# Attention with transposed q by head pairs, operands assembled by DMA, and per-batch work placed between heads

### Which function is being tuned?

```python
x = x + attention(layernorm(x)); x = x + ffn(layernorm(x)); x = x + ssm(layernorm(x)); x = x + ffn(layernorm(x))

def attention(x):                                  # x: 4 x 512 x 256
    q = (x @ Wq).reshape(4, 512, 16, 80);  q_nope, q_rope = q[..., :16], q[..., 16:]
    kv = ((x @ Wdkv) @ Wukv).reshape(4, 512, 16, 32);  k_nope, v = kv[..., :16], kv[..., 16:]
    q_rope, k_rope = apply_rope(q_rope), apply_rope(x @ Wkr)     # u * cos + rotate_half(u) * sin
    scores = (einsum('bqhd,bkhd->bhqk', q_nope, k_nope) + einsum('bqhd,bkd->bhqk', q_rope, k_rope)) / sqrt(80)
    attn = softmax(where(causal, scores, -1e9), axis=-1)
    return einsum('bhqk,bkhd->bqhd', attn, v).reshape(4, 512, 256) @ Wo
```

### What was edited?

The q projection is made transposed: two heads' rotary rows come out as 128 partitions by 512 tokens, and a second projection with the halves of the weights swapped gives the rotated operand. VectorE multiplies both by the transposed tables, GpSimd adds them, ScalarE and GpSimd make the halves. DMAs put the halves into the score operands Q, KA and KB, where high, low and plain rows stand one above the other, so that a score tile takes two products and the mask instead of three and the mask. The per-head splits, transposes and PSUM copies of q and k are gone. The sums of the probabilities come from a column of ones beside v, not from the exponentials' accumulator. The work that belongs to a batch is cut into jobs, and one job stands between the heads of another batch; only the first batch's jobs precede the heads, and only the last batch's output follows them. All 64 heads are unrolled, as one pipeline. The expert weights go in 32 pieces, both halves made by GpSimd, one piece in two heads.

```diff
-PIECES = 8
+PIECES = 4
...
+    QK = DR + 3 * DH
     with ExitStack() as ctx:
         t = Tensors(nc, ctx, "att")
-
-        QR = t.sb("QR", [P, TB, NH + 1, HD])
-        rot = t.sb("rot", [P, 2, NH + 1, DR])
+        Q, KB = t.sb("Q", [P, NH, 2, S], F16), t.sb("KB", [P, NH, S], F16)
+        KA, krl = t.sb("KA", [P, 2, S], F16), t.sb("krl", [DR, S], F16)
+        turned, rope = t.sb("turned", [P, 2, 2, S]), t.sb("rope", [P, 2, S])
+        pair = t.sb("pair", [P, 2, 2, S], F16)
+        qnh, qnl, knh, knl = (t.sb(n, [P, 2, S], F16) for n in ("qnh", "qnl", "knh", "knl"))
...
+        START = [("qn", 0), ("lat", 0), ("kn", 0), ("kr", 0), ("pair", 0), ("pair", 1), ("v", 0)]
+        def job_at(g):
+            b, h = divmod(g, NH)
+            if h % 2 == 0:
+                pr = g // 2 + 2
+                return ("pair", pr) if pr < NPR else None
+            name = {1: "oT", 3: "op", 5: "lat", 7: "qn", 9: "kn", 11: "kr", 13: "v"}.get(h)
+            n = b - 1 if h < 5 else b + 1
+            return (name, n) if name and 0 <= n < B else None
...
+        def moved_by(pr):
+            return 16 * 4 * (pr // 2 + 1)
...
+            def store(n):
+                e, q = divmod(n, PIECES)
+                sp.wait_ge(piece_low, n + 1)
+                sp.dma_start(split_w[e, :, :].rearrange("p (x n) -> p x n", x=2)[:, :, q * PIECE:(q + 1) * PIECE],
+                             halves[:, n % 2, :, :]).then_inc(piece_out[n % 2], 16)
+            def put_nope(job):
+                what, b = job
+                wait_drained(sp, job)
+                if b:
+                    sp.wait_ge(nope_in[1], HALF_IN * b)
+                for x, part in enumerate((qnh, qnl) if what == "qn" else (knh, knl)):
+                    sp.dma_start(nope[what == "kn", x, :, :].rearrange("(t p) n -> p t n", p=P), part[:, :, :]).then_inc(nope_out[what], 16)
+            def get_nope(job, half):
+                what, b = job
+                heads = slice(half * NH // 2, (half + 1) * NH // 2)
+                if b:
+                    sp.wait_ge(score_ready, 3 * (b * NH - NH // 2 * (1 - half)))
+                sp.wait_ge(nope_out[what], 32 * (b + 1))
+                for r, x in enumerate((0, 0, 1) if what == "qn" else (0, 1, 0)):
+                    rows = slice(DR + r * DH, DR + (r + 1) * DH)
+                    to = Q[rows, heads, 1, :] if what == "qn" else KB[rows, heads, :]
+                    sp.dma_start(to, nope[what == "kn", x, half * P:(half + 1) * P, :].rearrange("(h d) n -> d h n", d=DH)
+                                 ).then_inc(nope_in[half], 16)
+            def get_keys(b, half):
+                heads = slice(half * NH // 2, (half + 1) * NH // 2)
+                sp.wait_ge(rope_low, turn["kr", b] + 1)
+                sp.dma_start(KB[0:DR, heads, :], krl[:, :].unsqueeze(1).broadcast_to([DR, NH // 2, S])).then_inc(nope_in[half], 16)
+            def assemble(pr):
+                p = pr % (NH // 2)
+                if pr >= NH // 2:
+                    sp.wait_ge(score_ready, 3 * (2 * pr + 2 - NH))
+                sp.wait_ge(rope_high, turn["pair", pr] + 1)
+                for x in range(2):
+                    rows = slice(x * DR, (x + 1) * DR)
+                    sp.dma_start(Q[0:DR, 2 * p + x, :, :], pair[rows, pr % 2, 0, :].unsqueeze(1).broadcast_to([DR, 2, S])
+                                 ).then_inc(moved[pr % 2], 16)
+                sp.wait_ge(rope_low, turn["pair", pr] + 1)
+                for x in range(2):
+                    rows = slice(x * DR, (x + 1) * DR)
+                    sp.dma_start(Q[DR:2 * DR, 2 * p + x, 0, :], pair[rows, pr % 2, 1, :]).then_inc(moved[pr % 2], 16)
...
+            for g in range(NG):
+                b, h = divmod(g, NH)
+                if g % 2 == 0 and g >= 2 and g // 2 + 1 < NPR:
+                    assemble(g // 2 + 1)
...
+                if g % 2:
+                    n = g // 2
+                    store(n)
+                    if n + 2 < NE * PIECES:
+                        load(n + 2)
...
+            def project(out, wh, wl, at, width, b):
+                tok = slice(b * S, (b + 1) * S)
                 for k in range(KD):
-                    tok = ds(b * S, S)
-                    ins = product3(pe, bank[0][0:LAT, :], (wdh[:, k, :], wdl[:, k, :]), (XTh[:, k, tok], XTl[:, k, tok]),
+                    ins = product3(pe, out, (wh[:, k, at:at + width], wl[:, k, at:at + width]), (XTh[:, k, tok], XTl[:, k, tok]),
                                    k == 0, k == KD - 1)
-                ins.then_inc(lat_ready, 1)
+                return ins
...
+                if what == "pair":
+                    ins = project(bank[0][:, :], wrh, wrl, n % (NH // 2) * P, P, n // (NH // 2))
...
+                if what == "pair":
+                    ins = project(bank[1][:, :], wth, wtl, n % (NH // 2) * P, P, n // (NH // 2))
...
+            def scores(g, u):
+                b, h = divmod(g, NH)
+                if u == 0 and g % 2 == 0:
+                    pe.wait_ge(moved[g // 2 % 2], moved_by(g // 2))
+                    pe.wait_ge(rope_high, turn["kr", b] + 1)
+                    pe.wait_ge(nope_in[h // (NH // 2)], HALF_IN * (b + 1))
+                if g >= 1:
+                    pe.wait_ge(prob_ready, 3 * (g - 1) + u + 1)
+                bk, tiles = units[u]
+                for i, at in tiles:
+                    n, q = (i + 1) * P, slice(i * P, (i + 1) * P)
+                    out = bank[bk][:, at:at + n]
+                    pe.matmul(out, Q[:, h, 0, q], KA[:, b % 2, 0:n], start=True, stop=False)
+                    pe.matmul(out, Q[0:QK, h, 1, q], KB[0:QK, h, 0:n], start=False, stop=False)
+                    ins = pe.matmul(out[:, n - P:n], identb[:, :], upper_neg[:, :], start=False, stop=True)
+                ins.then_inc(score_ready, 1)
...
+            for job in START:
+                first_half(job)
+                second_half(job)
+            for u in range(3):
+                scores(0, u)
+            for g in range(NG):
+                job, more = job_at(g), g + 1 < NG
+                transpose_probs(g, 0)
+                transpose_probs(g, 1)
+                if more:
+                    scores(g + 1, 0)
+                first_half(job)
+                if g >= 1:
+                    weigh_values(g - 1)
+                if more:
+                    scores(g + 1, 1)
+                transpose_probs(g, 2)
+                if more:
+                    scores(g + 1, 2)
+                second_half(job)
+            weigh_values(NG - 1)
+            for job in (("oT", B - 1), ("op", B - 1)):
+                first_half(job)
+                second_half(job)
...
+            def probs(g, u):
+                bk, tiles = units[u]
+                act.wait_ge(max_ready, 3 * g + u + 1)
+                for i, at in tiles:
+                    n = (i + 1) * P
+                    ins = act.activation(prob[:, g % 2, p_at[i]:p_at[i] + n], bank[bk][:, at:at + n], ACT.Exp,
+                                         bias=nmax[:, g % 2, i:i + 1])
+                ins.then_inc(prob_ready, 1)
...
+            def high_rope(job):
+                what, n = job
+                if what not in ("pair", "kr"):
+                    return
+                r = turn[job]
+                act.wait_ge(summed, r + 1)
+                if what == "kr":
+                    ins = act.activation(KA[:, n % 2, :], rope[:, r % 2, :], ACT.Copy)
+                else:
+                    if n >= 2:
+                        act.wait_ge(moved[n % 2], moved_by(n - 2))
+                    ins = act.activation(pair[:, n % 2, 0, :], rope[:, r % 2, :], ACT.Copy)
+                ins.then_inc(rope_high, 1)
...
+            def outputs(g):
+                at = g % 2 * P
+                return bank[7][:, at:at + TB * (DH + 1)].rearrange("p (i d) -> p i d", d=DH + 1)
+            def invert_sums(g):
+                dve.wait_ge(out_ready, g + 1)
+                dve.reciprocal(rinv[:, :].unsqueeze(2), outputs(g)[:, :, DH:DH + 1]).then_inc(inverted, 1)
+            def normalise(g):
+                b, h = divmod(g, NH)
+                dve.wait_ge(inverted, g + 1)
+                dve.tensor_tensor(O[:, b % 2, :, h * DH:(h + 1) * DH], outputs(g)[:, :, 0:DH],
+                                  rinv[:, :].unsqueeze(2).broadcast_to([P, TB, DH]), ALU.mult).then_inc(out_copied, 1)
...
+                if what in ("pair", "kr"):
+                    r, table = turn[job], sinT if x else cosT
+                    if r >= 2:
+                        dve.wait_ge(summed, r - 1)
+                    to = turned[:, r % 2, x, :]
+                    if what == "kr":
+                        ins = dve.scalar_tensor_tensor(to, bank[x][:, :], ATT_SCALE, table[:, :], ALU.mult, ALU.mult)
+                    else:
+                        ins = dve.tensor_tensor(to, bank[x][:, :], table[:, :], ALU.mult)
...
+                low_probs(g, 0)
+                if more:
```

(301 more changed lines are left out.)

419 lines of the change are left out of this document (87 added, 332 removed).

### Where does the old version spend its time?

One profiled execution on the slowest core, in us unless ns is written; L12 is line 12 of the kernel. 1 busy time (PEld: TensorE's weight loads), 2 busy tenths in 40 slices (PEclk: granted clock), 3 DMA queues, 4 the chain that ended last, 5 costly groups with the idle time before them and its releaser, 6 DMA issues. The chain is left out here.

```text
span 1877.5 us, 44355 instructions
## 1 busy us (share of the span) xinstructions
PE 1483.6 (79%) x13322; PEld 1199.2 (64%) x13323; DVE 1299.5 (69%) x2350; ACT 710.2 (38%) x1849; POOL 732.4 (39%) x825
## 2 busy tenths in 40 slices
PE   3698697795983799997256689888988964999993
PEld 2475474673772699996123367777777752899982
DVE  5696796795877455553876599798898956555554
ACT  2385484582763233332245612222221222333330
POOL 0552552543530333331005366566564621333320
PEclk9798798897985899998578889999999975999997
DMA  3031131230226711111300000000000016511114
GB/s 98 26 104 51 47 103 28 67 103 8 91 76 203 269 45 48 50 47 42 116 0 12 12 1 1 1 1 0 0 0 0 0 68 214 207 50 45 47 40 149
DMA packets 80062, 116.06 MB, mean 62 GB/s; under 512 B 28866, under 2 KB 62915, under 8 KB 77699
## 3 DMA queue, kind: packets, MB, share of 16 engines
q1 hardware_dynamic: 69058, 89.09, 14.6%
q0 software_dynamic: 8832, 24.13, 4.3%
q10 hardware_dynamic: 2112, 2.10, 0.3%
HBM read 79.64 MB, written 35.13 MB: 61 GB/s over the span
## 5 line engine op out<-in xcount | busy, mean ns | idle before, releaser
L1928 DVE TENSOR_TENSOR_SCAN ssm_L<-ssm_bank,ssmh_identf 128x512 f32<-128x512 f32 x256 | 300.6, 1208 | 19.1 <-PE ssm_bank L1762 18.2
L1822 PEld LDWEIGHTS ssm_Y<-ssm_GL,ssmh_windows 128*128 128x128 f32 x2048 | 263.3, 194 | 58.5 <-issue 49.4
L1822 PE MATMUL ssm_Y<-ssm_GL,ssmh_windows 128*128 128x128 f32 x2048 | 283.5, 282 | 20.9 <-POOL ssm_GL L2045 10.6
L1043 ACT ACTIVATE ffn_h<-ffn_bank,ffn_b 128x256 f32<-128x256 f32 x368 | 154.6, 471 | 322.9 <-PE ffn_bank L114 322.9
L2045 POOL TENSOR_TENSOR ssm_GL<-ssm_L,ssml_G 128x512 f32<-128x512 f32 x160 | 217.4, 1363 | 134.8 <-DVE ssm_L L1928 123.2
L1199 DVE CAST ffn_hh<-ffn_h 128x512 f16<-128x512 f32 x184 | 78.6, 427 | 227.6 <-ACT ffn_h L1043 227.4
L874 POOL DMA_INDIRECT ffn_xs<-xn_rows,ffn_from_rows x92 | 91.6, 996 | 325.5 <-PE ffn_bank L951 221.1
L112 PE MATMUL ffn_bank<-ffn_hh,ffn_W 128*128 128x256 f16 x736 | 200.6, 273 | 3.4 <-DVE ffn_hl L1201 3.4
L113 PE MATMUL ffn_bank<-ffn_hl,ffn_W 128*128 128x256 f16 x736 | 200.6, 273 | 0.0
L114 PE MATMUL ffn_bank<-ffn_hh,ffn_W 128*128 128x256 f16 x736 | 200.6, 273 | 0.0
L1890 ACT ACTIVATE ssmh_windows<-ssml_dtx 128x32 f32 (+1 forms) x256 | 58.0, 228 | 345.7 <-PE ssm_Y L1822 336.2
(11 more groups left out here) (341 smaller groups left out, 3874.5 us busy)
## 6 DMA issues: line engine op xcount, KB each, us to landing
ffn_W<-split_w SPq DMA_DIRECT2D x16, 2048.0 KB, 13.4
att_piece<-in_ffn_w SPq DMA_DIRECT2D x64, 256.0 KB, 2.8
split_w<-att_piece_h SPq DMA_DIRECT2D x64, 128.0 KB, 1.7
split_w<-att_piece_l SPq DMA_DIRECT2D x64, 128.0 KB, 1.7
ffn_back<-y_rows SPq DMA_DIRECT2D x16, 512.0 KB, 5.1
xn_rows<-ffn_XN SPq DMA_DIRECT2D x8, 512.0 KB, 3.1
main_X<-in_x SPq DMA_DIRECT2D x1, 2048.0 KB, 8.3
ffn_b3b<-in_L_ffn_b SPq DMA_DIRECT2D x2, 1024.0 KB, 7.1
```

What stands on the lines that cost most here:

```text
L1043: ins_ = act.activation(h[layer][:, m, :], bank[1 + 2 * layer + u][:, (m % 2) * ST:(m % 2 + 1) * ST], ACT.Gelu, bias=bias[:, ds(e + m, 1)])
L1822: ins = pe.matmul(Y[:, ds(q * S + i * P, P)], windows[:, j % WINDOWS, i, AT - j * SP_:AT - j * SP_ + P], GL[:, j % RING, i, :], start=j == ...
L1928: dve.tensor_tensor_scan(flat(L[:, j % RING, :, :]), bank[j % 2][:, :], flat(identf4[:, :, :]), 0.0, ALU.mult, ALU.add).then_inc(s["scan_d ...
```

### How long did it take before?

| what | before |
|---|---|
| median of three runs | 1881.08 us (1879.5 to 1881.64) |
| profiled execution, its own time / its span | 1879.26 us / 1877.5 us |
| TensorE, VectorE, ScalarE, GpSimd busy over the span | 79%, 69%, 38%, 39% |
| the same, from 110 to 130 us (among the heads of the first batch) | 18.82, 18.96, 16.48, 10.82 of 20 us |
| the same, from 200 to 210 us (between two batches) | 4.16, 2.04, 0.00, 7.02 of 10 us, granted clock 0.50 |
| starts of TensorE's 480-column q matmuls at 177.36, 177.56, 177.76 us | 0.20 us apart |
| hardware DMA queue, 110 to 150 us | 4.06 MB, 31.8% of 16 engines |

### What happened to the run time?

Change in run time: -6.1%.

| what | before | after |
|---|---|---|
| median | 1881.23 us | 1766.35 us (four runs, 1762.41 to 1766.80) |
| ratio, 95% interval | | 0.9386 (0.937 to 0.9403) |
| profiled execution, its own time / its span | 1879.26 / 1877.5 us | 1762.41 / 1760.4 us |
| last update of x by the attention ends | 564.3 us | 446.3 us |
| attention, from its first matmul (37.1, 39.7 us) to that end | 527.2 us | 406.6 us |

The kernel became 114.9 us faster. The end of the attention came 118.0 us earlier in the profile. Everything behind the attention is as before, as the busy times of equal stretches of 1312 us show, first the kernel before, then the one after. Columns: stretch, its length, busy us and instructions of TensorE, its weight loads, VectorE, ScalarE and GpSimd, granted clock, DMA share, GB/s.

A forecast was written before the change was run, and what follows sets the result against it. TensorE was taken to bound the heads: 355 us of heads, 37 ahead, 13 last output and 3 weight splitting make 408 us against 524, 116 less, minus a few microseconds of DMA stalls: 1770 us, range 1740 to 1812 us.

The forecast's parts named there:

- a serial chain at half the clock: Between the batches of the kernel before: everything was said to wait on one serial chain with the clock halved.
- The loads of the engines: Among the heads after the change: TensorE 4.7 - 1.6 + 2.1 = 5.2 us a head, VectorE near 4.7 us.
- A drain of 512 elements: VectorE among the heads: 0.6 us each, two gained per head pair and thirteen a batch more, about 0.62 + 0.5 us a head.
- TensorE therefore bounds: Among the heads after the change: TensorE, at 5.2 us a head, sets the pace; with some waits 5.55 us.
- A head was put at 5.55 us: Attention's heads after the change: 5.55 us each with some waits, 64 of them 355 us.
- the first jobs and DMA hops: Ahead of the first head: the first batch's jobs and DMA hops take 37 us.
- The last output: End of the attention, behind the last head: 13 us.
- larger weights to split: A term of the attention's sum: 3 us for splitting larger weights.
- the 524 us before: The attention before the change, from about 40 us to 564 us, set against 408 us after.
- some 50 us of every batch: Each 131.5 us batch before: projection, rotary work, pipeline filling and output beside 81 us of heads, to become jobs filling the heads.
- The way to the other side: Pair copies queue behind weight pieces in one DMA queue: 32 stalls of some 5 us, about 1900 us; slower had chance 0.05.

### Why was the prediction right, and where one step was not?

The prediction was 1770 us, and the kernel took 1766.35 us, from 1881.23 us.

**The main cause: a batch's projections, rotary work and output run beside the heads of another batch.** Before, some 55 us of every 131.5 us batch had no heads in them. With that work put alone again, operands and transfers unchanged, the kernel took 1854.47 us, so 88 of the 115 us went back. In that run a batch took 124.3 us: 16 heads of 3.6 us and 67 us of work alone. With the work between the heads a batch takes 16 x 5.66 = 90.5 us. The 67 us cost 33 us there, since each engine does its part while others work on a head. TensorE's clock changes with it: in that run, from 164 to 222 us, without heads, the granted clock was 0.82, a mix of 1.2 GHz (0.50) and 2.4 GHz (1.00), and among the heads of the kernel after it is 1.00; how much of the 67 us comes of that was not separated. The prediction said that between the batches everything waits on a serial chain at half the clock. That holds for a part: before, TensorE was busy for 19.28 us of 170 to 190 us at 0.97, and only then for 4.20 us of 190 to 210 us, at 0.59 and 0.50.

**The lighter score operands make the room for it.** That is argued and not shown: before, TensorE and VectorE were both busy for about 94% among the heads, but overlap with the old operands was not tried. Two products for three, no transposes and no PSUM copies of transposed q and k, together with sums from a column of ones and weight pieces split by GpSimd alone, brought a head from 4.79 to 3.6 us where it runs without jobs; what each of these gave was not measured. By themselves they gave little: with the work alone, the kernel was only 27 us faster than before, because the stand-alone part grew from 55 to 67 us a batch; in it ScalarE waited 54 us over four batches for the copies that put the operands together. These 12 us a batch are in the 88 us, so 88 us is the price of that arrangement and not of missing overlap alone.

**The loads of the engines were right.** TensorE was put at 5.2 us a head and is busy for 5.25; VectorE was put near 4.7 and is busy for 4.48. A drain of 512 elements was put at 0.6 us and starts 0.60 us ahead of its follower. (Two of them a pair are 0.60 us a head, not the 0.62 us put.)

**The step that failed is "TensorE therefore bounds" the heads.** If so, the time would follow TensorE's work one for one. A third score product, 34 us of added matmuls, cost 18 us. Five matmuls less in a pair's projection, 32 us less, gave 19 us. VectorE's drains done twice, some 38 us of work on an engine that is idle for a fifth of the heads, cost 17 us. Work added to either engine, or taken off TensorE, thus shows by about half. The chain of the heads runs from engine to engine: scores, maxima, exponentials, transposes, halves. TensorE covers the chain with a job's matmuls where they are long, and waits for it where they are short. In the kernel after it waited 18.3 us of 300 for exponentials, with the third product 9.2 us, and with the five matmuls gone 30.7 us for exponentials and low halves. TensorE's timeline of the kernel after shows which jobs are short. From one batch to the next it waits for exponentials behind the head without a job, then behind those with the transposed output, the latent, the keys and the values, and again behind the one without a job:

```profile
166.36 0.55 PE L556 MATMUL att_bank<-main_identf,att_prob 128*128 128x128 f32 x3 [1.49 <-ACT att_prob L608]
...
177.67 0.55 PE L556 MATMUL att_bank<-main_identf,att_prob 128*128 128x128 f32 x3 [1.22 <-ACT att_prob L608]
...
200.64 0.53 PE L556 MATMUL att_bank<-main_identf,att_prob 128*128 128x128 f32 x3 [0.70 <-ACT att_prob L608]
...
223.77 0.55 PE L556 MATMUL att_bank<-main_identf,att_prob 128*128 128x128 f32 x3 [0.65 <-ACT att_prob L608]
...
247.51 0.55 PE L556 MATMUL att_bank<-main_identf,att_prob 128*128 128x128 f32 x3 [1.25 <-ACT att_prob L608]
...
259.08 0.55 PE L556 MATMUL att_bank<-main_identf,att_prob 128*128 128x128 f32 x3 [1.48 <-ACT att_prob L608]
```

All 17 such waits from 100 to 400 us stand behind one of these five kinds of head, and none behind a head with a pair of heads' projections, the plain query rows, the rotary key or the output projection. The second half of a job, which runs shortly ahead of the wait, is at most some 0.7 us of matmuls in the five kinds (none in two of them) and some 1.3 us in the others. A kernel with evenly sized jobs was not tried.

The Trainium skill, page "Perfetto Trace Analysis", section "Identifying the Most-Contended Engine", says that matmul busy time is no good measure of how close TensorE is to roofline, and points to the kernel's FLOPs and to weight-load time instead. The trace fits that: matmuls are busy for 278 of 300 us and weight loads for 197, and cutting matmuls gave about half of their length. By weight loads VectorE, with 237 us, would be the busier engine; but work added to VectorE, too, showed by less than half (17 of 38 us).

**Why the number still held.** A head was put at 5.55 us and takes 5.66, with 0.05 us more work on TensorE and 0.06 us more waiting than was put: 64 heads make 362 us for 355. Ahead of them 37 us were put for the first jobs and DMA hops. The first scores stand 27.9 us behind the attention's first matmul, and the first normalised output 13.4 us behind these, 7.7 us more than a head, so 35.6 us. The last output takes 9.0 us from the last normalised head to the end of the last update of x, where 13 us were put. And the first matmul starts 2.6 us later than before (39.7 for 37.1 us), where 3 us were put for larger weights to split. That makes 409 us for 408. On the other side of the difference, the 524 us before were counted from a copy at 39.9 us; from its first matmul the attention took 527.2 us. And "some 50 us of every batch" was read from a head of 5.08 us in mid-batch; with the average of 4.79 it is 55 us. The heads are 7 us over and the output 4 us under; that such misses cancel is luck.

**The way to the other side did not come.** Pair copies stalling behind the weight pieces were to cost 5 us a pair, to about 1900 us; 32 such stalls on 1770 us are 1930 us, so that sum was not right either. From 100 to 400 us TensorE's scores waited for a pair copy three times, 2.4 us in all; only the first head waited long, 7.3 us. A pair's copies are issued about a head ahead of their use, and they land in 2.1 to 2.5 us (medians), though the DMA engines carry 163 GB/s.

### What carries over to other kernels?

Count what a batch costs outside its pipeline, and move that work between the steps of another batch; here 67 us alone became 33 us in between. What it costs there is neither zero nor its full length on the busiest engine: with TensorE at 93% and VectorE at 79%, work added to either one, or taken off TensorE, showed by about half. Before calling an engine the bound, add a known load to it and to its neighbour and compare the slopes.

### What was not expected of the hardware?

The hardware DMA queue moved more bytes at a worse rate for its engines. Among the heads before, 4.06 MB in 40 us took 31.8% of the sixteen engines; after, from 100 to 400 us, 48.51 MB took 60.9%: 101 against 162 GB/s, so 3.2 against 2.7 GB/s for each percent. TensorE lost only 2.4 us of these 300 us to waits for pair copies. The copies from one set of partitions to another, in rows of 1 KB, land as follows (KB each, median us to landing):

```profile
att_Q<-att_pair SPq DMA_DIRECT2D x64, 128.0 KB, 2.5
...
att_KB<-att_krl SPq DMA_DIRECT2D x8, 512.0 KB, 5.5
att_Q<-att_pair SPq DMA_DIRECT2D x64, 64.0 KB, 2.1
```

Half the bytes save 0.4 us of 2.5, so most of the time of copies of this size does not go with their bytes: a straight line through both, an estimate, leaves 1.7 us at no bytes. That differs from one kind of transfer to another, as the stores of weight halves in the kernel before show, which landed in 1.7 us whole:

```profile
split_w<-att_piece_h SPq DMA_DIRECT2D x64, 128.0 KB, 1.7
```

The Trainium skill, page "DMA: Bandwidth & Descriptors", section "Anatomy of one DMA — SWDGE (gpsimd) path", puts a fixed cost of about 2 us on a DMA of the software queue. The pair copies, on the hardware queue, come near it, and the stores stay below it; for these the measured times hold.
